# The gate of the iterated steps as one Silu on ScalarE, in the slots of the main loop

**Profiler page.** How to read it: one execution, slowest core, us unless ns; L and a number is a source line. 1 busy time by engine, 2 the same in 40 slices (tenths; PEclk the granted TensorE clock), 3 DMA queues, 4 the chain that set the end, 5 groups by cost and what they waited for, 6 DMA issues and landing times.

```text
span 10850.8 us, 207363 instructions
## 1 busy us (share of the span) xinstructions
PE 9168.9 (84%) x63317; PEld 7932.9 (73%) x63844; DVE 8314.4 (77%) x40151; ACT 6113.3 (56%) x19257; POOL 7957.7 (73%) x8404
## 2 busy tenths in 40 slices
PE   6778888888888888888888888888888888888876
PEld 5667777777777777777777777777777777777765
DVE  5556678888787878878788787878878788787767
ACT  3445555555555555655555555555655555565544
POOL 5777777777777777777777777777777777777732
PEclk8888999999999999999999999999999999999987
DMA  3333333333333333333333333333333333333310
GB/s 95 110 109 108 112 109 107 111 109 108 110 110 109 108 111 108 110 109 109 110 109 109 109 110 109 108 111 108 109 110 110 108 110 111 107 109 109 105 55 3
DMA packets 441870, 1136.57 MB, mean 105 GB/s; under 512 B 134864, under 2 KB 162000, under 8 KB 440656
## 3 DMA queue, kind: packets, MB, share of 16 engines
q0 software_dynamic: 393216, 1074.27, 34.4%
q1 hardware_dynamic: 47568, 49.04, 1.5%
HBM read 1118.57 MB, written 4.19 MB: 103 GB/s over the span
## 4 chain that ended last, share of the span: by engine, by line
POOL 67%; issue 23%; PE 6%; ACT 3%; DVE 1%; POOLq 0%; another core or an unknown queue 0%; DMA 0%; DVEq 0%; ACTq 0%
POOL G L457 66%; ACT dg L847 1%; PE bank L615 1%; PE bank L617 1%; PE bank L490 1%; PE bank L735 1%; PE bank L529 0%; ACT prT L842 0%; PE bank L697 0%; PE bank L651 0%; PE bank L534 0%; DVE G L1320 0%; ACT pr L838 0%; ACT sg L872 0%; ACT hT L903 0%
## 5 line engine op out<-in xcount | busy, mean ns | idle before, releaser
L457 POOL DMA_INDIRECT G<-in_table,row x8192 | 7866.5, 960 | 2555.6 <-issue 2496.1
L615 PE MATMUL bank<-dg,G 128*128 128x128 f32 x16384 | 3485.5, 297 | 547.8 <-issue 450.5
L617 PE MATMUL bank<-G,dg 128*128 128x128 f32 x16384 | 3423.7, 293 | 0.0
L615 PEld LDWEIGHTS bank<-dg,G 128*128 128x128 f32 x16384 | 2766.6, 212 | 690.0 <-issue 569.6
L617 PEld LDWEIGHTS bank<-G,dg 128*128 128x128 f32 x16384 | 2751.0, 211 | 0.0
L847 ACT ACTIVATE dg<-ident,wt 128x128 f32<-128x128 f32 x8192 | 2497.2, 399 | 0.0
L842 ACT ACTIVATE prT<-bank 128x512 f32<-128x512 f32 x1494 | 755.3, 538 | 1463.5 <-PE bank L490 1462.8
L529 PE MATMUL bank<-kT,qz 128*128 128x512 f32 x2048 | 1070.8, 605 | 77.5 <-ACT qz L833 38.5
L534 PE MATMUL bank<-vv,prT 128*128 128x16 f32 x8192 | 1006.0, 264 | 44.3 <-ACT prT L842 44.3
L534 PEld LDWEIGHTS bank<-vv,prT 128*128 128x128 f32 x8192 | 969.7, 194 | 90.9 <-ACT prT L842 69.2
L697 PE MATMUL bank<-VV,prT 128*128 128x128 f32 x2560 | 473.3, 321 | 518.8 <-ACT prT L842 518.8
(11 more groups left out here) (220 smaller groups left out, 15127.5 us busy)
## 6 DMA issues: line engine op xcount, KB each, us to landing
G<-in_table,row POOLq DMA_INDIRECT x8192
adjA<-in_adj SPq DMA_DIRECT2D x64, 256.0 KB, 2.8
adjB<-in_adj SPq DMA_DIRECT2D x64, 256.0 KB, 2.9
xin<-in_x SPq DMA_DIRECT2D x16, 256.0 KB, 4.0
x<-in_x SPq DMA_DIRECT2D x16, 256.0 KB, 3.5
out_y<-xo SPq DMA_DIRECT2D x15, 256.0 KB, 2.6
G<-in_pkq SPq DMA_DIRECT2D x1, 512.0 KB, 7.1
G<-in_pkk SPq DMA_DIRECT2D x1, 512.0 KB, 8.1
```

Source lines behind the costliest of these rows:

```text
L457: gp.indirect_dma_start(out=G[i][:, j, :], out_offset=None, in_=a["table"][:, :], in_offset=bass.IndirectOffsetOnAxis(ap=row[i][:, j:j + 1 ...
L615: pe.matmul(psK, G[i][:, j, 0:D], dg[:, j, :], start=j == 0, stop=j == TOPK - 1, skip_group_check=True)
L617: last = pe.matmul(psV, dg[:, j, :], G[i][:, j, D:2 * D], start=False, stop=j == TOPK - 1, skip_group_check=True)
```

**Old kernel.**

| what | us |
|---|---|
| time, median of 3 runs | 10834.39 (10831.49 to 10837.73) |
| profiled execution, its own time | 10852.64 |
| its span in the profile | 10850.8 |
| TensorE busy | 9168.9 (84%) |
| VectorE busy | 8314.4 (77%) |
| GpSimd busy | 7957.7 (73%) |
| ScalarE busy | 6113.3 (56%) |
| 8192 gathers (L457): busy, idle just before them | 7866.5, 2555.6 |
| chain that ended last: GpSimd, "issue" | 67%, 23% |
| granted TensorE clock, mean share of full speed | 0.935 |

**Computes.**

```python
def step(h, _):
    h = h + 0.01 * jnp.tanh(h)
    h = h * jax.nn.sigmoid(h)                  # the gate
    h = _layernorm(h, ln_w, ln_b)              # eps = 1e-05
    h = jnp.einsum('bsc,dc->bsd', h, W) + b
    return (h, None)
x, _ = jax.lax.scan(step, x, None, length=N_ITERS)
...
# the memory: for each of 8 heads and each row, 16 rows of the tables
k = jnp.einsum('bnhk,bnhkd->bnhd', kv_scores, keys_table[ind])
v = jnp.einsum('bnhk,bnhkd->bnhd', kv_scores, values_table[ind])
```

**Change tried.** In the slots ScalarE makes the gate with one `Silu`, in place, and tells TensorE and VectorE by the semaphore that the product on VectorE raised before. The product in the slots goes. Silu gives half of what (tanh + 1) times h gave, so the variance gets `EPS` and not `4 * EPS`. TensorE gets a wait of its own for the sum out of bank 5 that VectorE made ahead of the product. The counts that the end part waits for follow.

```diff
@@ TensorE, slot
                 if F is not None:
+                    if at(n - 1, LC) is not None:
+
+                        pe.wait_ge(wo_used, v)
                     pe.wait_ge(h2_ready, steps(pe, p, like, F))
                     transposes(psH, flat(h1), h2t_ready)
@@ ScalarE, slot
                 if F is not None:
                     act.wait_ge(h1_ready, steps(act, p, like, F))
-                    act.activation(sg[:], h1[:], ACT.Tanh, scale=0.5).then_inc(sg_ready, 1)
+                    act.activation(h1[:], h1[:], ACT.Silu).then_inc(h2_ready, 1)
@@ VectorE, slot
-                if F is not None:
-                    dve.wait_ge(sg_ready, steps(dve, p, like, F))
-                    dve.scalar_tensor_tensor(out=h1[:], in0=sg[:], scalar=1.0, in1=h1[:], op0=ALU.add,
-                                             op1=ALU.mult).then_inc(h2_ready, 1)
...
-                    newton = list(rsqrt_steps(mv[:, 0:TILES, 1], 4 * EPS, 0, TILES))
+                    newton = list(rsqrt_steps(mv[:, 0:TILES, 1], EPS, 0, TILES))
@@ VectorE, end part
             def step_gate(c, i):
-                dve.wait_ge(CHAINS[c][2], BASE[c] + i + 1)
+                dve.wait_ge(CHAINS[c][2], i + 1)
```

**Estimate beforehand.** GpSimd's gathers were taken to bound the slots; 60 us gained there against 110 to 180 us of second-load latency past the slack, some caught by unseen waits, summed to about +90 us: 10925 us, range 10800 to 11080 us.

**Outcome.** The kernel now needs 4.8% more time.

With the change the kernel takes 11363.95 us (median of 4 runs, 11350.7 to 11371.63), against 10836.06 us for the kernel before on the same chip: a ratio of 1.0485, 95% interval 1.0473 to 1.0497. It is 528 us slower, and the time lies above the predicted range.

What follows compares the result with a forecast made beforehand.

Steps and rivals of the forecast that it cites:

- The direction: Whole kernel: slower by over 0.2% with chance 0.72, the sum about +90 us; faster by over 0.2% had 0.17.
- the place: Second table load, just ahead of the memory attention's exponential: on the path to the prT copy that TensorE awaits each slot.
- Where the slots were bound: Slots before the change: GpSimd's gathers set the pace, TensorE waiting about 1.0 us a slot before the sums.
- The product's effect on GpSimd: Gathers starting inside VectorE's product take 1.21 against 0.95 us; removing it at 420 steps gives GpSimd 60 us.
- Two loads a step, the first free: Silu between exponentials: two table loads a step, 840 in all; the first falls into idle time ahead of the transposed copies.
- The second load's latency against the slack: Ahead of the memory attention's exponential: 1.28 to 1.4 us in 30 of 32 slots, 38 to 42 us against 31 us.
- the rest left over: Second load's latency beyond the slack: 7 to 11 us a batch, 16 times, 110 to 180 us.
- that a wait costs TensorE only its own length: Slot loop: the second load was counted as 1.28 to 1.4 us of added latency, with no term for TensorE's clock.

**Why the prediction was wrong.**

I predicted 10925 us, from 10800 to 11080 us; it was 11364 us. The direction and the place were right, the size was not.

- **Where the slots were bound: right.** Before the change, gathers on GpSimd set the pace, with about 1 us a slot of idle time on TensorE ahead of the sums of gathered rows. With the loads taken out (Tanh in place of Silu, no other change, so that the gate isn't computed) GpSimd set it again, and the kernel took 0.9934 of the time before.
- **The product's effect on GpSimd: right.** I gave the product's removal 60 us, since gathers that start inside it last longer (1.21 against 0.95 us). With the loads out the kernel gained about 72 us, the gathers 54 us. The Trainium skill (SBUF — State Buffer, SBUF: two separate sides) names a pair of ports that VectorE and GpSimd share under a lock, and says that a VectorE operation with two inputs in SBUF contends for it, though only with a GpSimd operation that reads SBUF. Both inputs of the product were in SBUF, and the 54 us agree with such a lock; no run here shows what the issue of a gather reads.
- **Two loads a step, the first free: two loads, yes.** Silu stands between exponentials, and there are 839 loads of 1283 ns in the slots. The Trainium skill (ScalarE activation tables: per-element evaluation and per-set limits, What a function is on this engine) gives 1283 ns between functions of two sets; the trace shows the same. A pause of 0.8 us on ScalarE ahead of the gate, where the first load stands, cost nothing (ratio 0.9940 against 0.9934); a full 1.4 us was not tried there.
- **The second load's latency against the slack: the latency was right, the rest left over was not there.** The second load stands ahead of the exponential of the memory's attention, for whose probabilities TensorE waits. I took 1.28 to 1.4 us for it in 30 of 32 slots, against 31 us of slack a batch, and had 110 to 180 us left over. The exponential did move by 1.43 us, and in slots at full clock TensorE's waits grew by 1.37 us (0.62 and 1.65 us, where it was 0.90). But such slots started 20.18 us apart, as the mean slot before (20.23 us): the slack held all of it. Over the whole span the new waits come to 317 us and the idle time ahead of the sums gave back 470 us, so by this term alone the kernel wouldn't have lost.
- **The step that failed: that a wait costs TensorE only its own length.** The sum had no term for TensorE's clock, and that term is the result. The main cause of the 528 us: the load ahead of that exponential gives TensorE two waits close together (0.62 and 1.16 us in one slot, 0.62 and 1.65 us in others), and in part of the slots its granted clock falls to half around them, for six to seven microseconds in the slot looked at, so that the matmuls behind run at half speed. TensorE's busy time grew by 681 us with no matmul more (some 30 us of it are records missing before), and its mean clock fell from 0.935 to 0.878. What shows it: with all loads kept and seven needless matmuls a slot put into those waits, the clock was 0.959 and the time 0.9958 of before, where it had been 1.0485. And a pause as long as the load in its place, with no load, gave 1.0377 and a clock of 0.889.
- **The row that I should have read.** The page of before showed 0.935 as the mean granted clock of a kernel whose TensorE is 84% busy, so in part of the slots there were pieces at half speed already, and I had the wait for the copied probabilities in each slot before me (30.5 us in 32 slots). The two don't prove that a longer wait costs clock, as slots with that wait ran at full clock too, but they were reason enough for a term and a wider range; I used neither.

What stays open: which slots lose the clock. In the kernel after it fell behind waits of 0.62 and 1.16 us, and three slots in a row had waits of 0.62 and 1.65 us without a fall. Open too is the fifth of the loss that a pause ahead of the exponential alone doesn't give (1.0485 - 1.0377 = 0.0108, about 117 us). It shows as clock again (0.878 against 0.889), and hardly as waiting for the Silu: the idle time ahead of the transposes of the gate's result was 89.7 us with both loads, 83.8 us with that pause and no load, and 91.7 us in the kernel before. That the first load also eats slack was argued, not tested.

**What to carry to other kernels.**

Where TensorE is close to the bound, price a new wait on it twice: once as itself, and once, as an upper bound, as the work behind it at half clock; a granted clock below 1 in busy slots tells that waits may already reach it. Slack isn't linear: here 0.80 us of delay cost nothing clear of the noise, and 0.66 us more cost 1.1 us for each step. A function of another table set between two exponentials costs two loads, and what counts is on which side of the path each stands; where such a wait can't be avoided, a few matmuls into an unused piece of a bank that TensorE has to itself can be cheaper than the idle time.

**What the runs showed of the hardware that was not expected.**

- The granted clock, with TensorE's waits of 0.62 and 1.16 us 2.1 us apart, was 0.50 from 5439 us until past 5445 us, though TensorE was busy for all that time but the second wait. A pair of 128x128 matmuls started every 0.43 us in it.
- Waits of 0.62 and 1.65 us, with 1.6 us of work between them, left the granted clock at 1.00 in three slots in a row (5460, 5480 and 5500 us), though they are longer than those behind which it fell.
- Adding 838 us of matmuls made the kernel 5% faster: 11364 to 10819 us, on two chips on which the kernel before took 10836 and 10870 us.
- A table load of 1283 ns delayed what followed by 1.43 us, as it overlapped neither neighbour; four 128-column copies on ScalarE that each last 0.31 us delayed it by 0.80 us together, and with a scale taken from a column such copies started every 0.29 us.
